# Combining two gathered expert results per row: a new split of the adds between GpSimd and VectorE, counts read one gather ahead, another bank for one expert result, five stores of the output

### What does this kernel compute?

```python
x = x + attention(layernorm(x), adj, Wq, bq, Wk, bk, Wv, bv)
xf = layernorm(x)
probs = softmax(xf @ router_w + router_b)           # 1354 x 8
topk_p, topk_i = top_k(probs, 2)
h = einsum('td,edh->teh', xf, w1) + b1              # per expert, H = 512
gated = silu(h @ wg + bg) * (h @ wv + bv)
y = gated @ w2 + b2                                 # back to D = 256
x = x + y[expert of choice 0] * gate0 + y[expert of choice 1] * gate1
```

### What was edited?

GpSimd's loop over the 22 gathers is rewritten. The count for the next gather is read before the wait for this one. From the second gather on, the choice gathered one step earlier is weighted and added right behind the gather, for all 11 tiles of choice 0 and tiles 0 to 3 of choice 1; tiles 4 and 5 of choice 1 follow behind the last gather. The multiplication by the gate is a tensor_tensor with the gate broadcast, in place of a tensor_scalar. VectorE adds choice 1 for tiles 6 to 10 alone, and in the last pipeline steps takes the expert numbers from registers loaded earlier. The down product of block 27 goes to another PSUM bank, which is free when SiLU of block 28 has read it. The output is stored in five parts: tiles 0-3, 6-8, 4-5 and 9 by SyncE, 10 by ScalarE's queue.

```diff
--- before.py
+++ after.py
@@ -82,6 +82,7 @@
     FIRST = 2
 
     FACTORS = [(0, 2 * PER), (2 * PER, TILES - 2 * PER)]
+    BY_POOL = 6
     SCALE = float(D) ** -0.5
 
     def width(t):
@@ -272,6 +273,9 @@
                 return (SPARE, COMB, 3, COMB)[i]
             return COMB if i < DRAIN else (COMB, 0, 1, 2)[(i - DRAIN) % 4]
 
+        def y_bank(b):
+            return BANK_G[b % 2] if b == BLOCKS - 2 else BANK_Y
+
         def out_count(i):
             n = i // 2 + 1
             return 32 * n if n <= 2 else 64 + 16 * (n - 2)
@@ -332,6 +336,7 @@
         gate_in, gate_exp = sem("gate_in"), sem("gate_exp")
         gathered = [[sem(f"gathered{t}_{k}") for k in range(TOPK)] for t in range(TILES)]
         part_added, added, result_out = sem("part_added"), sem("added"), sem("result_out")
+        weighted, pool_added = sem("weighted"), sem("pool_added")
         pool_passed, ys_cleared = sem("pool_passed"), sem("ys_cleared")
 
         def r32(ap):
@@ -377,6 +382,10 @@
             step(engine.tensor_tensor(tmp, mean, y, ALU.mult))
             step(engine.tensor_scalar(shift, tmp, -1.0, None, ALU.mult))
             queue.sem_inc(factors_done)
+
+        def store_result(engine, t0, t1):
+            engine.dma_start(out[t0 * P:t1 * P, :].rearrange("(t p) d -> p t d", p=P), x1[:, t0:t1, :]
+                             ).then_inc(result_out, 16)
 
         PASSES = ((1, 0), (0, 1), (0, 0))
 
@@ -537,14 +546,15 @@
                 load_down(e)
                 load_bias(e)
 
-            HALF = TILES // 2
-            for t in (0, HALF):
-                sp.wait_ge(added, t + HALF)
-                sp.dma_start(out[t * P:(t + HALF) * P, :].rearrange("(t p) d -> p t d", p=P), x1[:, t:t + HALF, :]
-                             ).then_inc(result_out, 16)
-            sp.wait_ge(added, TILES)
-            sp.dma_start(out[span(TILES - 1, LAST), :], x1[:LAST, TILES - 1, :]).then_inc(result_out, 16)
-            sp.wait_ge(result_out, 48)
+            sp.wait_ge(pool_added, PER)
+            store_result(sp, 0, PER)
+            sp.wait_ge(added, TILES - 2 - BY_POOL)
+            store_result(sp, BY_POOL, TILES - 2)
+            sp.wait_ge(pool_added, BY_POOL)
+            store_result(sp, PER, BY_POOL)
+            sp.wait_ge(added, TILES - 1 - BY_POOL)
+            store_result(sp, TILES - 2, TILES - 1)
+            sp.wait_ge(result_out, 16 * 5)
             sp.wait_ge(y_out, 16 * BLOCKS)
 
         @block.gpsimd
@@ -700,30 +710,38 @@
                 product_lo(e)
                 down_lo(e)
 
-            def add_first(t):
-
-                n = width(t)
-                pool.wait_ge(gathered[t][0], 16)
-                G.tensor_scalar(picked[:n, t, 0, :], picked[:n, t, 0, :], gates[:n, 0, t:t + 1], None, ALU.mult
-                                ).then_inc(part_added, 1)
-                pool.wait_ge(part_added, 2 * t + 1)
-                G.tensor_tensor(x1[:n, t, :], x1[:n, t, :], picked[:n, t, 0, :], ALU.add).then_inc(part_added, 1)
-
-
-            for k in range(TOPK):
-                for t in range(TILES):
-                    if k == 0 and t >= 3:
-                        add_first(t - 3)
-                    if k == 1 and t < 3:
-                        add_first(TILES - 3 + t)
-                    n = width(t)
-                    done = pool.value_load(needs[0:1, k, t:t + 1], min_val=1, max_val=BLOCKS)
-                    pool.wait_ge(y_out, 16 * done)
-                    pool.sem_inc(pool_passed)
-                    pool.indirect_dma_start(
-                        out=picked[:n, t, k, :], out_offset=None, in_=ys,
-                        in_offset=bass.IndirectOffsetOnAxis(ap=ypos_i[:n, t, k:k + 1], axis=0)
-                    ).then_inc(gathered[t][k], 16)
+            def blocks_needed(k, t):
+                return pool.value_load(needs[0:1, k, t:t + 1], min_val=1, max_val=BLOCKS)
+
+            order = [(k, t) for k in range(TOPK) for t in range(TILES)]
+            summed = [(0, t) for t in range(TILES)] + [(1, t) for t in range(BY_POOL)]
+
+            def add_choice(k, t):
+                n = width(t)
+                pool.wait_ge(gathered[t][k], 16)
+                G.tensor_tensor(picked[:n, t, k, :], picked[:n, t, k, :],
+                                gates[:n, k, t:t + 1].broadcast_to([n, D]), ALU.mult).then_inc(weighted, 1)
+                pool.wait_ge(weighted, summed.index((k, t)) + 1)
+                if k == 1:
+                    pool.wait_ge(part_added, t + 1)
+                G.tensor_tensor(x1[:n, t, :], x1[:n, t, :], picked[:n, t, k, :], ALU.add
+                                ).then_inc((part_added, pool_added)[k], 1)
+
+            done = blocks_needed(*order[0])
+            for i, (k, t) in enumerate(order):
+                n = width(t)
+                later = blocks_needed(*order[i + 1]) if i + 1 < len(order) else None
+                pool.wait_ge(y_out, 16 * done)
+                pool.sem_inc(pool_passed)
+                pool.indirect_dma_start(
+                    out=picked[:n, t, k, :], out_offset=None, in_=ys,
+                    in_offset=bass.IndirectOffsetOnAxis(ap=ypos_i[:n, t, k:k + 1], axis=0)
+                ).then_inc(gathered[t][k], 16)
+                done = later
+                if 0 < i <= TILES + PER:
+                    add_choice(*order[i - 1])
+            for t in range(PER, BY_POOL):
+                add_choice(1, t)
 
         @block.scalar
         def _(act):
@@ -988,6 +1006,8 @@
                     down_hi(2)
             for s in range(BLOCKS + 3):
                 experts(s)
+            act.wait_ge(added, TILES - BY_POOL)
+            act.dma_start(out[span(TILES - 1, LAST), :], x1[:LAST, TILES - 1, :]).then_inc(result_out, 16)
 
         @block.tensor
         def _(pe):
@@ -1344,9 +1364,13 @@
                     b = s - 2
                     pe.wait_ge(w2_lo, e_y + 1)
                     pe.wait_ge(gT_lo, b + 1)
-                    if b > 0:
+                    if 0 < b < BLOCKS - 2:
                         pe.wait_ge(y_sum, b)
-                    against(ps[:, BANK_Y, 0:D], gT[b % 2], e_y, (AT_HI2, AT_LO2), D, KH).then_inc(y_mm, 1)
+                    elif b == BLOCKS - 2:
+                        pe.wait_ge(silu_done, BLOCKS - 1)
+                    elif b == BLOCKS - 1:
+                        pe.wait_ge(y_sum, b - 1)
+                    against(ps[:, y_bank(b), 0:D], gT[b % 2], e_y, (AT_HI2, AT_LO2), D, KH).then_inc(y_mm, 1)
             pe.wait_ge(experts_set, 2)
             for s in range(BLOCKS + 2):
                 experts(s)
@@ -1739,7 +1763,7 @@
             def add_second(t):
                 n = width(t)
                 dve.wait_ge(gathered[t][1], 16)
-                dve.wait_ge(part_added, 2 * t + 2)
+                dve.wait_ge(part_added, t + 1)
                 V.scalar_tensor_tensor(x1[:n, t, :], picked[:n, t, 1, :], gates[:n, 1, t:t + 1],
                                        x1[:n, t, :], ALU.mult, ALU.add).then_inc(added, 1)
 
@@ -1747,7 +1771,12 @@
                 return tile_of(bias[:, :, B_AT[p]:B_AT[p] + B_SIZES[p]], e % B_SLOTS, P)
 
             def experts(s):
-                e_y, e_gu = experts_of(mybir.EngineType.DVE, s)
+                if s < BLOCKS:
+                    e_y, e_gu = experts_of(mybir.EngineType.DVE, s)
+                else:
+                    e_y = last_down[s - BLOCKS]
+                if BLOCKS - 3 <= s < BLOCKS - 1:
+                    last_down.append(dve.value_load(step_experts[0:1, s + 5, 0:1], min_val=0, max_val=E - 1))
                 if 0 <= s < BLOCKS:
                     dve.wait_ge(bias_in, 16 * e_gu + 16)
                     dve.wait_ge(g_mm, s + 1)
@@ -1777,11 +1806,12 @@
                     dve.wait_ge(y_mm, b + 1)
                     if b >= YSUMS:
                         dve.wait_ge(y_out, 16 * (b - YSUMS + 1))
-                    V.tensor_tensor(ysum[:, b % YSUMS, :], ps[:, BANK_Y, 0:D], bias_part(e_y, 2), ALU.add
+                    V.tensor_tensor(ysum[:, b % YSUMS, :], ps[:, y_bank(b), 0:D], bias_part(e_y, 2), ALU.add
                                     ).then_inc(y_sum, 1)
+            last_down = []
             for s in range(BLOCKS + 2):
                 experts(s)
-            for t in range(TILES):
+            for t in range(BY_POOL, TILES):
                 add_second(t)
```

### What does the profiler show before the change?

How to read it: one execution, slowest core, us unless ns; L and a number is a source line. 1 busy time by engine, 2 the same in 40 slices (tenths; PEclk the granted TensorE clock), 3 DMA queues, 4 the chain that set the end, 5 groups by cost and what they waited for, 6 DMA issues and landing times.

```text
span 422.7 us, 8132 instructions
## 1 busy us (share of the span) xinstructions
PE 385.8 (91%) x2273; PEld 333.4 (79%) x2273; DVE 309.8 (73%) x737; ACT 178.5 (42%) x312; POOL 277.4 (66%) x303
## 2 busy tenths in 40 slices
PE   1999989989999999999999688699899999999980
PEld 0888869869899899899788576588788878888870
DVE  4677867978689889888796994576666767666754
ACT  1375493554554454455443363253233222233310
POOL 3633867985396596685687660887896750477772
PEclk9999999999999999999999989899999999999996
DMA  6861559859779689688569965547864732233245
GB/s 208 290 235 53 201 182 362 275 164 314 207 243 322 202 276 316 187 296 280 183 227 343 365 186 192 214 149 234 279 224 155 267 108 71 87 92 92 66 128 184
DMA packets 54486, 89.43 MB, mean 212 GB/s; under 512 B 4659, under 2 KB 34811, under 8 KB 53421
## 3 DMA queue, kind: packets, MB, share of 16 engines
q1 hardware_dynamic: 43044, 75.33, 53.5%
q10 hardware_dynamic: 8776, 8.03, 6.0%
q0 software_dynamic: 2624, 5.56, 4.4%
HBM read 56.13 MB, written 32.77 MB: 210 GB/s over the span
## 4 chain that ended last, share of the span: by engine, by line
PE 66%; DVE 9%; DMA 9%; issue 8%; POOL 4%; POOLq 1%; ACT 1%; ACTq 0%; DVEq 0%
PE ps L997 26%; PE ps L1306 20%; PE ps L1201 6%; DMA xblk<-expert_rows 3%; PE ps L1203 3%; DVE acc L1418 3%; PE ps L1149 2%; DMA expert_out<-ysum 2%; PE ps L1340 2%; PE ps L1282 1%; PE ps L1051 1%; DMA picked<-expert_out,ypos_i 1%; POOL picked L723 1%; DMA expert_rows<-xn_all,posi_all 1%; DMA x<-in_x 1%
## 5 line engine op out<-in xcount | busy, mean ns | idle before, releaser
L592 POOL TENSOR_TENSOR lo<-raw,hi 128x512 fp32r<-128x512 f32 x62 | 80.9, 1334 | 54.9 <-DVE acc L1418 48.7
L1306 PE MATMUL ps<-weights,bT_hi 128*128 x232 | 73.3, 397 | 0.0
L997 PE MATMUL ps<-hi,w1T_lo 128*128 128x512 f32 x128 | 52.9, 413 | 1.1 <-DVE w1T_lo L1359 1.0
L1306 PE MATMUL ps<-weights,bT_lo 128*128 x116 | 49.0, 423 | 3.6 <-issue 3.6
L997 PE MATMUL ps<-hi,w1T_hi 128*128 128x512 f32 x128 | 50.6, 395 | 0.0
L1306 PEld LDWEIGHTS ps<-weights,bT_hi 128*128 128x128 f32 x232 | 44.3, 191 | 7.7
L997 PE MATMUL ps<-lo,w1T_hi 128*128 128x512 f32 x128 | 50.3, 393 | 0.0
L1201 PE MATMUL ps<-v,pT_hi 128*128 128x256 f32 (+3 forms) x242 | 44.8, 286 | 0.7 <-DVE pT_lo L1359 0.7
L1754 DVE TENSOR_TENSOR ps<-ps,bias 128x512 f32<-128x512 f32 x29 | 20.3, 699 | 32.4 <-PE ps L1306 23.1
L1418 DVE SCALAR_TENSOR_TENSOR acc<-raw,b1T,acc 128x512 f32<-128x512 f32 x48 | 42.0, 874 | 1.4
L1306 PE MATMUL ps<-weights,gT_hi 128*128 x232 | 42.7, 282 | 0.0
(11 more groups left out here) (226 smaller groups left out, 973.9 us busy)
## 6 DMA issues: line engine op xcount, KB each, us to landing
expert_rows<-zeros SPq DMA_DIRECT2D x11, 1024.0 KB, 10.7
raw<-in_L_ffn_wg SPq DMA_DIRECT2D x8, 1024.0 KB, 6.5
raw<-in_L_ffn_wv SPq DMA_DIRECT2D x8, 1024.0 KB, 7.5
products<-ring SPq DMA_DIRECT2D x28, 256.0 KB, 5.7
landed<-products SPq DMA_DIRECT2D x7, 1024.0 KB, 7.7
adj_sb<-in_adj SPq DMA_DIRECT2D x10, 677.0 KB
bias<-biases SPq DMA_DIRECT2D x8, 640.0 KB, 5.9
w1raw<-in_L_ffn_w SPq DMA_DIRECT2D x8, 512.0 KB, 5.2
```

The costliest lines, as they stand in the source:

```text
L592: G.tensor_tensor(lo[j % RAWS][:, k, :], raw[j % RAWS][:, k, :], r32(hi[j % HIS][:, k, :]), ALU.subtract).then_inc(m_lo, 1)
L997: last = nc.tensor.matmul(o, a, b, start=begins and n == 0, stop=ends and n == len(m) - 1)
L1306: last = nc.tensor.matmul(o, stationary[i][:, k, :], part(e, ats[j] + k * width, width), start=n == 0, stop=n == len(m) - 1)
```

### How fast was the old version?

| what | us |
|---|---|
| median of 3 runs | 423.81 (423.6 to 424.92) |
| the profiled execution | 424.42 |
| span of its trace | 422.7 |
| TensorE busy in the span | 385.8 (91%) |
| VectorE busy | 309.8 (73%) |
| ScalarE busy | 178.5 (42%) |
| GpSimd busy | 277.4 (66%) |

### What happened to the run time?

Change in run time: +0.79%.

The kernel after the change takes 428.55 us (median of 15 runs, 425.27 to 431.43), the kernel before 424.98 us in the same comparison (15 runs, 422.26 to 428.3). The ratio is 1.0079, 95% interval 1.0046 to 1.0112: slower by about 3.4 us. The forecast was 423.9 us, in a range of 422.0 to 427.0, and no change. The kernel before was itself 1.2 us slower in this comparison than its median of 423.81 us in the table.

The account below looks back on a forecast made before the run. GpSimd was taken to bound the end: the last gather 1.4 us later (25.9 us from the tenth), then 8.0 us instead of 9.4, cancelling at a 422.7 us span. Predicted kernel time 423.9 us, range 422.0 to 427.0.

Parts of the forecast that it names:

- Which way the long steps count: Tenth to last gather on GpSimd: seven long steps (gather behind multiply and add), five short, instead of four and eight; 1.4 us later.
- 25.9 forecast: GpSimd from tenth to last gather: 7 x 2.8 + 5 x 1.25 = 25.9 us, so the last gather starts at 414.7 us.
- a long step of 2.8 us: GpSimd's gather behind multiply and add: from about 3.43 us, reading ahead saves about 0.45 us, the tensor_tensor multiply 0.2 us.
- The rival that the prediction named: The 0.60 us idle is the gather's own start; long steps stay 3.2 us, kernel about 426.7 us; slower given 0.35.
- 8.0 us behind the last gather: From last gather's start to span's end: 8.0 us against 9.4, since large stores no longer meet the last gather.
- The terms named in the prediction: Behind the last gather: GpSimd weights and adds two tiles, 4.6 us, then two store issues and about 3 us of landing.
- The two adds on GpSimd at the end: Behind the last gather GpSimd weights and adds two tiles: 1.4 + 4 x 0.8 = 4.6 us.
- the forecast of no change: Whole kernel: later last gather and shorter end cancel, span stays at 422.7 us; no change given 0.41.
- The premise: End of the kernel before: bound by GpSimd, waiting for no block from its tenth gather, 388.89 us, to its last, 413.31 us.

### Why was the prediction wrong?

**The main cause of the slowdown** is the weighting and adding of second choices on GpSimd. With all of them back on VectorE and the rest of the change kept (the five stores too, though in another order and waiting for VectorE), the kernel took 421.82 us, 0.9954 of the kernel before, instead of 1.0079 of it: the moved adds cost 5.3 us. Put alone into the kernel before, six of them made it 1.021 times as long (1.012 to 1.030). GpSimd issues the gathers in order, so four more multiplies and adds between gathers push back every gather behind them. VectorE, from which they were taken, did such an add in about 0.40 us, and needed 4.43 us for all eleven. The rest of the change gives some of this back.

**Which way the long steps count** was right: the prediction named seven gathers behind a multiply and an add where there had been four, and a later last gather. It put that at 1.4 us. Counted from a mark in the block pipeline, VectorE's gate bias add of the 26th of the 29 blocks, it was 4.7 us. From the tenth gather to the last passed 29.9 us, where 24.4 were measured before and 25.9 forecast.

**The step that failed first: a long step of 2.8 us.** The prediction took the 0.60 us of idle time before a gather behind an add for the read of the count, which is right, and expected it to fall to 0.16 us since the count is read one gather ahead, which is wrong for this program. Ahead in data is not ahead in order: the read for the next gather still stood between the add and the gather. The idle stayed at 0.60 us, and the step took 3.04 us, although the multiply came out cheaper than expected, 0.63 us against 0.74. With the read moved behind the gather the idle fell to 0.15 us and a step took 2.6 us. Seven steps averaged 3.31 us with their waits, 23.2 us instead of the 19.6 us forecast: 1.7 us of the difference are the step's size, 1.9 us the waits and the longer gather of the next paragraph. The step of 3.43 us in the kernel before, from which the forecast was worked out, was also an undisturbed one: its four long steps took 14.3 us, 3.6 each, as the two around its own 74-row gather were longer. The rival that the prediction named, that the idle belongs to the gather and not to the read, fell too: its size of the step (3.2 us) was near, its reason was not.

**A term that was missing: waits on a short gather.** Adding a tile directly behind the next gather leaves less time for it to land. The gathers of 128 rows landed in about 2.8 us and were in time. The 74-row gather of choice 0 took 5.4 us, and GpSimd waited 0.88 us for it; it also held GpSimd for 1.39 us instead of 0.99. With the read moved, the same gather held up a store of the block results too: GpSimd waited 3.74 us for a block whose store landed in 3.8 instead of 1.7 us, and with tile 10 cut to 64 rows 2.17 us. So the time with the read moved alone stayed where it was, 1.0081 of the kernel before (1.0038 to 1.0124).

**The second step that failed: 8.0 us behind the last gather.** It took 9.9 us. (The terms named in the prediction, 4.6 us, two store issues and about 3 us, leave 0.4 us for the issues, where one took 0.3 to 0.5 us; that slip is small beside the 1.9 us missed.) The prediction held that the last gather landed late (5.27 us) because large stores of the output met it, and would land in time once they were spread. It landed in 5.83 us. The cause is its 74 rows: cut to 64 rows it landed in 2.6 us, and the stretch was 8.0 us. The stores were not out of its way either: 384 KB were issued 1.3 us behind its start, and 0.8 us behind it in the kernel with 64 rows, which landed in time all the same. The trace of the kernel before had the answer already: the 74-row gather of choice 0, with no store of the output near it, took 4.8 us to land and 1.42 us on GpSimd (its line of the timeline, and the landing time of the gathers in that window):

```profile
392.48 1.42 POOL L723 DMA_INDIRECT picked<-expert_out,ypos_i  x1 [0.76 <-issue]
...
DMA to landing us min/median/max: 4.8/4.8/4.8
```

The two adds on GpSimd at the end, by which the prediction sized this stretch, finished at 417.35 us, before VectorE's last add at 418.96 us.

**With both steps taken out**, that is with the read moved behind the gather and both gathers of tile 10 cut to 64 rows, the kernel after took 421.2 us against 421.79, ratio 1.002 (0.998 to 1.006), near the forecast of no change. Its interval still overlaps that of the kernel after, 1.0046 to 1.0112. From the tenth gather to the last passed 27.2 us (25.9 forecast), and 8.3 us behind it (8.0). The agreement is in part luck, as a wait of 2.17 us for a block, which the forecast did not have, stood against steps of 2.6 us instead of 2.8. This kernel leaves out the experts' results of ten rows.

**The premise was half right.** "The end is bound by GpSimd" is what the chain of waits shows for the kernel before, but a second path ended at nearly the same time: VectorE's adds start behind the last block's sum, the first store behind the fifth of them, and the span ended 7.6 us behind that store. With tile 10 cut to 64 rows and its last gather landing 2.9 us sooner, the kernel before did not get faster (1.0045, 1.0005 to 1.0084). The same path is the likely limit of what taking the second choices off GpSimd gave, 5.3 us where the gathers were 7.5 us shorter: VectorE's adds ran there without a gap, and the span ended 7.8 us behind the first store. In the kernel after this path is relieved: its first store is issued at 405.8 us, ahead of the last gather.

**What stays open.** The two traces differ by 5.2 us behind the mark, the medians by 3.6 us, the ratio's interval ends at 1.0112, 4.8 us. There is one trace of each kernel, and whether the difference of about 1.6 us lies ahead of the mark or in the spread of single executions is not settled. In the other kernels too the stretch behind the mark and the ratio part by 0.5 to 1.9 us, so a difference of that size behind the mark shows nothing by itself. The bank change and the stores were not tried one by one, nor any count of rows but 64, 74 and 128. Together with the early add and the cheaper multiply they leave the kernel at 0.9954 of the time before once the moved adds are undone.

### To carry to other kernels

Work put between the issues of an engine that dispatches in order delays every issue behind it, so it belongs where nothing waits behind it, also if the other engine seems the busier one. A value read ahead helps only if the read also stands elsewhere in the engine's order, behind the issue and before the compute. Before crediting the end of a kernel to the last link of its chain, look for the second path, here VectorE's adds and the output's stores, and compare traces from a mark inside the kernel rather than by their spans. And read a late landing beside its like: the other gather of 74 rows, 4.8 us in the same trace, told more than the stores that were near.

### What did the runs show of the hardware?

- Gathers of 74 rows issued by GpSimd took 4.5 to 5.8 us from their start to their landing over all traces (4.5 in the kernel before with the second choices added, 5.8 in the kernel after), and 1.35 to 1.43 us on the engine. Those of 64 rows took 2.4 to 2.7 us, one of them 3.2, and 0.90 to 0.97 us; those of 128 rows mostly 2.7 to 3.1 us and 0.94 to 1.04 us. The Trainium skill, page "DMA: Bandwidth & Descriptors", section "Why a DMA increments its semaphore by 16 and not by 1", says that the number of engines is the largest one up to 16 that divides the slowest dimension of both access patterns, with an exception for some direct copies. By that rule it would be 2 for 74 rows and 16 for 64 and 128. The landing times agree with it; which engines carried the rows is not shown by a run here.
- A 128 KB store issued 2.0 us behind the start of such a gather landed in 3.8 us instead of 1.7.
- On GpSimd a 128x256 multiply by a value per partition took 0.94 us as tensor_scalar and 0.62 us as tensor_tensor with the value broadcast; an add of two 128x256 tiles took 0.74 us.
- A register read between a compute instruction and a gather cost 0.45 us of idle time, although in the kernel after the queue began the read at 364.6 us, together with the add, which ended at 365.36 us; the gather started at 365.96 us. Between two gathers without compute the idle time was 0.30 us before the change too, with the read there; between two scatters without a read, at 205.45 us, it was also 0.30 us.
